# A four-stage image kernel on eight cores: the scan stage without GpSimd, with its denominators summed on TensorE

## Chip, cores, metric

One Trainium2 chip, 8 cores. Each core computes one image of the batch of 8 on its own; no core waits for another. The metric is device microseconds of the slowest core. The kernel before takes 409.3 us (median of 3 runs, 407.92 to 409.43).

## The reference, cut to what matters

The image has C = 96 channels of 32 x 32 = 1024 pixels (N). Four residual layers follow one another, each behind a group norm over 3 channels: attention, attention on sampled pixels, a mixing layer, a depthwise 13 x 13 convolution.

```
x = x + L0(gn(x))      # attention, 8 heads of 12
x = x + L1(gn(x))      # offsets, bilinear sampling, attention
x = x + L2(gn(x))      # mixing
x = x + L3(gn(x))      # depthwise 13x13 and 3x3, identity, each with batch norm
```

The mixing layer, in which most of the change lies:

```
k, v, r = Wk x, Wv x, sigmoid(Wr x)                 # C x N each
step t:  p = max(pp, u + k_t);  e1 = exp(pp - p);  e2 = exp(u + k_t - p)
         y_t = (e1*aa + e2*v_t) / (e1*bb + e2)
         p2 = max(pp + w, k_t); f1 = exp(pp + w - p2); f2 = exp(k_t - p2)
         aa, bb, pp = f1*aa + f2*v_t, f1*bb + f2, p2
h = r * (y forward + y backward) * 0.5
out_g = Wo (layer norm over channels of h);  y = leaky(bn(conv3x3(x)))
result = out_g * gamma_g + y * gamma_s
```

## The kernel before, in words

x stays in SBUF as 96 partitions x 1024. The stages are written engine by engine: each stage has a function tensor, scalar, vector, gpsimd and sync, and the order of the lines in it is the order of that engine's queue. All else is ordered by semaphores.

**First norm.** Norm.tensor (line 98) issues 9 zero matmuls (keep_clock), waits for the channel moments from VectorE, averages them over groups with a small matmul (line 101), and issues 8 more zero matmuls. In the first layer the function wait_group_avg stands ahead of it on TensorE's queue (line 1416): it waits for the memset of the zeros and for the load of the averaging matrix. So the zero matmuls too stand behind that load. Behind them come the waits for the weights (wait_weights, line 1420), three more zero matmuls, and the query and key products (line 334), which need the normalized x (line 432).

**Mixing stage** (rwkv, line 863), whole rows of 96 x 1024, for two directions d. TensorE makes the products with the weights k, v and r (line 928), subtracts running maxima with a matmul by minus the identity (line 934), does the 3 x 3 convolution as 9 taps in each of two halves (line 958) and, at the end, turns h (line 974) and turns the normalized result back (line 982), with 10 zero matmuls behind each. VectorE does the scans over pixels (line 1063: the peak, bb for the denominator, aa for the numerator, each in both directions), the products e1*bb and e1*aa (lines 1086 and 1088), the sums of the denominators (line 1091), the gate (line 1099), the common denominator (lines 1103 and 1106), the numerators across (lines 1111 and 1114), h by one Newton step (lines 1119 to 1121), the statistics of the layer norm (lines 1127 and 1130), its small steps for each half (lines 1135 to 1141), and the two additions to x (lines 1146 and 1151). ScalarE does the exponentials, the logarithm of the common denominator, and the two forms of the convolution's result. GpSimd does seven products and sums of whole rows (lines 1158 to 1170): the difference ahead of direction 1, f2*v and e2*v of both directions, the sums of both numerators, and the difference that makes the leaky form. SyncE issues the load of a table for the last stage.

PSUM is four regions of two banks each. Region 0 holds the peak's products and the argument of f2 of direction 1, then the small products, and last the result; region 2 holds the argument of e1 and e2 of direction 0, then the second half of the turned h; region 3 holds v, then the convolution.

**Last stage** (depthwise, line 1194) begins with the same norm: 4 zero matmuls, the group matmul behind VectorE's statistics of x (lines 76 to 79), 8 zero matmuls, 3 more, then the turning of the rows (line 1232).

Of the kernel before, what the change touches and what calls it, by code (L numbers as in the profile page):

```python
# [47 lines left out]
class Norm:  # L48
# [148 lines left out]
def attention(nc, tag, bufs, x, mean, rstd, ident, warm, copies, v_source, v_weights, proj, proj_bias, sems,  # L197
              norm=None, x_ready=None, qk_weights=None, q_scale=None, made=None, pair_ready=None, other=None):
# [3 lines left out]
    with ExitStack() as ctx:  # L202
# [58 lines left out]
        def tensor(pe):  # L261
# [64 lines left out]
            if here:  # L326
                do("tensor first", pe)
                norm.tensor(pe, ring[0][0:C, 0:2], pv[:])
# [529 lines left out]
WARM_TURN = 10  # L858
GATE_MAX = 1e30
# [3 lines left out]
def rwkv(nc, tag, bufs, x, mean, rstd, norm, x_ready, weights, const, eps, warm, cols, set_states, states, sems, prefetch):  # L863


    with ExitStack() as ctx:
# [17 lines left out]
        conv, conv_neg = sb("conv", [C, N]), sb("conv_neg", [C, N])  # L884
# [9 lines left out]
        ps_turned, ps_out = [regions[1], regions[2]], regions[0]  # L894

# [26 lines left out]
        def tensor(pe):  # L922
# [22 lines left out]

            pe.wait_ge(D["peak_done"][1], 1)
# [6 lines left out]
            pe.wait_ge(S["v_out"], 1)  # L953
            for i in range(HALVES):
                for t in range(9):
                    dy, dx = divmod(t, 3)
                    rows = xhat[:, i * H // 2 + dy:(i + 1) * H // 2 + dy, dx:dx + W]
                    ins = pe.matmul(ps_conv[0:C, i, :].rearrange("p (y x) -> p y x", x=W), weights["conv"][:, t, :], rows,  # L958
                                    start=(t == 0), stop=(t == 8))
            ins.then_inc(S["conv_done"], 1)  # L960

# [24 lines left out]
        def scalar(act):  # L986
# [20 lines left out]

            norm.scalar(act)
# [10 lines left out]
            weights_of_states(1)  # L1019
            weights_of_states(0)  # L1020
            act.wait_ge(S["r_done"], 1)
            act.activation(gate[:], whole(ps_r), ACT.Exp, scale=-1.0).then_inc(S["gate_done"], 1)

# [5 lines left out]
            for i in range(HALVES):  # L1029
# [5 lines left out]
            act.wait_ge(S["small_done"], 1)  # L1035
            act.activation(turn_mix[:, C:], ps_small[0:C, 0, 0:C], ACT.Copy).then_inc(S["turn_mix_done"], 1)
            act.activation(shift[:], ps_small[0:C, 1, 0:1], ACT.Copy, scale=cols["gamma_g"]).then_inc(S["shift_done"], 1)

            act.wait_ge(S["xhat_ready"], 1)
            act.wait_ge(S["shift_done"], 1)  # L1040
            act.activation(x[:], x[:], ACT.Identity, bias=shift[:]).then_inc(S["x_shifted"], 1)

            act.wait_ge(S["conv_done"], 1)
            act.activation(conv[:], whole(ps_conv), ACT.Relu, bias=cols["bn_b"], scale=cols["bn_scale"])
            act.activation(conv_neg[:], whole(ps_conv), ACT.Relu, bias=cols["leak_b"],
                           scale=cols["leak_scale"]).then_inc(S["conv_out"], 1)
            act.wait_ge(S["table_loaded"], 3)
            for i in range(HALVES):
                runs = slice(i * CHUNKS_HALF, (i + 1) * CHUNKS_HALF)
                act.wait_ge(S["var_done"], i + 1)  # L1050
                act.activation(std[:, runs], moments[:, runs, 1], ACT.Sqrt, bias=eps[:, 0:1]).then_inc(S["std_done"], 1)

        def vector(dve):
# [24 lines left out]
            for d in range(DIRECTIONS):  # L1078
# [3 lines left out]
            def summed(d):  # L1082

                dve.wait_ge(D["bb_done"][d], 1)
                dve.wait_ge(D["e1_done"][d], 1)
                dve.tensor_tensor(den[d][:], e1[d][:], before(bb, d), ALU.mult).then_inc(D["den_link"][d], 1)  # L1086
                dve.wait_ge(D["aa_done"][d], 1)
                dve.tensor_tensor(num[d][:], e1[d][:], before(aa, d), ALU.mult).then_inc(D["num_link"][d], 1)
                dve.wait_ge(D["e2_done"][d], 1)
                dve.wait_ge(D["den_link"][d], 1)  # L1090
                dve.tensor_tensor(den[d][:], den[d][:], e2[d][:], ALU.add).then_inc(D["den_done"][d], 1)  # L1091

            for d in range(DIRECTIONS):
                dve.wait_ge(D["f2v_done"][d], 1)
                scan(aa, d, f1[d][:], f2v[d][:], 0.0, ALU.mult, ALU.add).then_inc(D["aa_done"][d], 1)
            summed(1)
            summed(0)
# [3 lines left out]
            for d in range(DIRECTIONS):  # L1101
                dve.wait_ge(D["den_done"][d], 1)
            done(dve.tensor_tensor(common[:], den[0][:], den[1][:], ALU.mult))
            dve.wait_ge(S["gate_kept"], 1)
            for i in range(HALVES):
                dve.tensor_tensor(common[:, half(i)], gate[:, half(i)], common[:, half(i)], ALU.mult
                                  ).then_inc(S["common_done"], 1)

            for d in (1, 0):
                dve.wait_ge(D["num_done"][d], 1)  # L1110
                ins = dve.scalar_tensor_tensor(out=num[d][:], in0=num[d][:], scalar=-0.5, in1=den[1 - d][:], op0=ALU.mult,  # L1111
                                               op1=ALU.mult)
            done(ins)
# [10 lines left out]
            for i in range(HALVES):  # L1124
# [6 lines left out]
                ins.then_inc(S["var_done"], 1)  # L1131
            for i in range(HALVES):
                runs = slice(i * CHUNKS_HALF, (i + 1) * CHUNKS_HALF)
                dve.wait_ge(S["std_done"], i + 1)
                done(dve.reciprocal(scale[:, runs], std[:, runs]))
                dve.tensor_scalar(var[:, runs], moments[:, runs, 1], eps[:, 0:1], -0.5, ALU.add, ALU.mult)
                done(dve.tensor_tensor(square[:, runs], scale[:, runs], scale[:, runs], ALU.mult))
                done(dve.tensor_tensor(square[:, runs], square[:, runs], var[:, runs], ALU.mult))
                done(dve.scalar_tensor_tensor(out=scale[:, runs], in0=square[:, runs], scalar=1.5, in1=scale[:, runs],
                                              op0=ALU.add, op1=ALU.mult))  # L1140
# [3 lines left out]
            dve.wait_ge(S["leaky_done"], 1)  # L1144
            dve.wait_ge(S["x_shifted"], 1)
            dve.scalar_tensor_tensor(out=x[:], in0=conv[:], scalar=cols["gamma_s"], in1=x[:], op0=ALU.mult, op1=ALU.add
                                     ).then_inc(S["x_mixed"], 1)
# [6 lines left out]
        def gpsimd(pool):  # L1154
            set_states(pool)
            pool.wait_ge(S["ku_out"], 1)
            pool.wait_ge(D["peak_done"][1], 1)
            pool.tensor_tensor(ahead[:], before(peak, 1)[0:C], ku[:], ALU.subtract).then_inc(D["ahead_done"][1], 1)
            for d in range(DIRECTIONS):
                pool.wait_ge(S["v_out"], 1)  # L1160
                pool.wait_ge(D["f2_done"][d], 1)
                pool.tensor_tensor(f2v[d][:], f2[d][:], v[:], ALU.mult).then_inc(D["f2v_done"][d], 1)
            for d in (1, 0):
                pool.wait_ge(D["e2_done"][d], 1)
                pool.tensor_tensor(e2v[d][:], e2[d][:], v[:], ALU.mult).then_inc(D["e2v_done"][d], 1)
                pool.wait_ge(D["num_link"][d], 1)
                pool.wait_ge(D["e2v_done"][d], 1)
                pool.tensor_tensor(num[d][:], num[d][:], e2v[d][:], ALU.add).then_inc(D["num_done"][d], 1)
            pool.wait_ge(S["conv_out"], 1)
            pool.tensor_tensor(conv[:], conv[:], conv_neg[:], ALU.subtract).then_inc(S["leaky_done"], 1)  # L1170
# [136 lines left out]
def program(nc, t, out, scratch):  # L1307
    with ExitStack() as ctx:
# [249 lines left out]
        def put_taps(sp):  # L1558
# [9 lines left out]
            sems, norm=norm("l0", 0, 0), x_ready=[(s, DMA_INC) for s in x_in], qk_weights=qk_weights[0], q_scale=HEAD_DIM ** -0.5,  # L1568
# [4 lines left out]
                   "gpsimd first": fill_v_rows, "gpsimd": fill_stacks, "tensor first": wait_group_avg, "tensor": wait_weights,  # L1573
# [142 lines left out]
```

## Time and profile before

| | |
|---|---|
| median of three runs | 409.3 us |
| the profiled execution's own time | 410.19 us |
| its span (slowest core, core 0) | 408.3 us |
| the other cores' spans | 403.7 to 406.2 us |
| busy: PE, DVE, ACT, POOL | 87%, 77%, 51%, 18% of the span |
| first norm up to the first products | 0 to about 13 us |
| mixing stage up to the last norm's group matmul | 312.6 to 380.6 us |

PE is TensorE's matmul side, DVE VectorE, ACT ScalarE, POOL GpSimd. An fp32 matmul leaves two records (PE MATMUL). A line of the timeline says where it starts, how long it lasted, engine, line of the kernel, operation, output and inputs, how many are merged in it, and in brackets how long the engine was idle before it and what ended that.

### The profile page before, as it was taken

How to read it: one execution, taken by the hardware profiler on the slowest of the kernel's cores; microseconds unless marked ns; L12 is line 12 of the kernel's file. 1: busy time of each engine (PE TensorE's matmuls, PEld its weight loads, DVE VectorE, ACT ScalarE, POOL GpSimd, SP SyncE). 2: the span in 40 equal slices, each digit the busy share in tenths (PEclk: the TensorE clock that was granted, in tenths of full speed). 3: DMA queues.
4: the chain of work that ended last, by engine and by line, in shares of the span. 5: the costliest groups of instructions: out<-in, count | busy, mean ns of one | idle time of the engine just before them, and what ended most of it. 6: DMA issues, size and time to landing. Idle time of an engine off the chain costs nothing. (4 is left out here: it accounts for less than half of the span.)

```text
span 408.3 us, 7259 instructions; the slowest of 8 cores (403.7 to 408.3 us)
## 1 busy us (share of the span) xinstructions
PE 356.7 (87%) x2955; PEld 169.1 (41%) x2955; DVE 314.5 (77%) x561; ACT 207.5 (51%) x251; POOL 73.7 (18%) x87
## 2 busy tenths in 40 slices
PE   4999999999999999998999999999997899309893
PEld 1455333333333453564554333333333333106593
DVE  2676999999971538786768999999515799997892
ACT  1353678777777124302516787777772393062311
POOL 6950000000000000282000000000003095802000
PEclk9999999999999699999999999999997899757999
DMA  7198000000010010000980000000001999900001
GB/s 182 38 234 181 2 1 3 2 1 2 3 29 2 2 39 2 0 1 2 226 188 0 2 2 1 2 3 1 3 2 29 114 116 131 74 0 1 2 5 40
DMA packets 42657, 17.02 MB, mean 42 GB/s; under 512 B 38240, under 2 KB 39872, under 8 KB 42624
## 3 DMA queue, kind: packets, MB, share of 16 engines
q1 hardware_dynamic: 42288, 16.29, 24.7%
q8 instruction: 23, 0.38, 0.4%
q10 hardware_dynamic: 336, 0.27, 0.2%
q14 instruction: 10, 0.08, 0.1%
HBM read 6.96 MB, written 0.68 MB: 19 GB/s over the span
## 5 line engine op out<-in xcount | busy, mean ns | idle before, releaser
L447 DVE TENSOR_REDUCE l_maxima<-l_ring 128x1 f32<-128x512 f32 x256 | 163.0, 678 | 15.2 <-PE l_ring L287 13.8
L422 ACT ACTIVATE l_probs<-l_scores 128x1024 f32<-128x1024 f32 x128 | 131.3, 1026 | 59.2 <-PE l_scores L309 59.2
L321 PE MATMUL l_pv<-l_probs,v_ext_sb 128*32 128x256 f32 x1024 | 81.8, 391 | 4.5 <-ACT l_weighed L416 3.4
L287 PE MATMUL l_ring<-k_swapped_sb,q_swapped_sb 64*128 64x512 f32 x128 | 51.4, 461 | 0.0
L287 PE MATMUL l_ring<-k_stack_sb,q_stack_sb 64*128 64x512 f32 x128 | 50.3, 457 | 0.7 <-DVE k_stack_sb L441 0.7
L309 PE MATMUL l_scores<-q_swapped_sb,k_swapped_sb 64*128 64x512 f32 x128 | 49.3, 452 | 0.0
L309 PE MATMUL l_scores<-q_stack_sb,k_stack_sb 64*128 64x512 f32 x128 | 48.2, 448 | 0.0
L523 POOL TENSOR_TENSOR l_turned<-l_turned,l_inv 128x96 f32<-128x96 f32 x16 | 5.6, 350 | 221.5 <-DVE l_inv L478 221.5
L321 PEld LDWEIGHTS l_pv<-l_probs,v_ext_sb 128*32 128x32 f32 x1024 | 20.6, 107 | 49.0 <-ACT l_probs L422 45.1
L309 PEld LDWEIGHTS l_scores<-q_swapped_sb,k_swapped_sb 64*128 64x128 f32 x128 | 19.6, 184 | 26.9 <-issue 26.0
L309 PEld LDWEIGHTS l_scores<-q_stack_sb,k_stack_sb 64*128 64x128 f32 x128 | 19.3, 184 | 27.1 <-issue 26.4
L473 DVE STREAM_TRANSPOSE l_turned<-l_weighed 128x256 f32<-128x256 f32 x16 | 7.0, 437 | 23.8 <-ACT l_weighed L416 23.8
L287 PEld LDWEIGHTS l_ring<-k_stack_sb,q_stack_sb 64*128 64x128 f32 x128 | 20.0, 184 | 7.6 <-issue 5.5
L287 PEld LDWEIGHTS l_ring<-k_swapped_sb,q_swapped_sb 64*128 64x128 f32 x128 | 20.3, 184 | 3.1 <-issue 2.5
L974 PE MATMUL l_region<-l_turn_mix,l_h 96*128 96x192 f32 x16 | 5.5, 535 | 16.5 <-DVE l_h L1121 16.5
L835 POOL TENSOR_TENSOR samp_six<-samp_weighed 128x576 f32<-128x576 f32 x8 | 11.8, 1480 | 39.8 <-DVE samp_weighed L818 39.8
L692 PE MATMUL samp_samples<-img_sb,samp_wx 128*128 128x288 f32 x64 | 17.3, 415 | 0.7 <-DVE samp_weighed L818 0.5
L958 PE MATMUL l_region<-l_xhat_sb,w_conv_sb 128*96 128x512 f32 x36 | 15.6, 592 | 0.0
L1243 PE MATMUL l_psum<-rows_t_sb,toeplitz_sb 128*32 128x32 f32 x576 | 14.1, 256 | 1.2 <-issue 0.8
L1243 PEld LDWEIGHTS l_psum<-rows_t_sb,toeplitz_sb 128*32 128x32 f32 x576 | 13.6, 135 | 2.1 <-issue 2.1
L818 DVE TENSOR_TENSOR samp_weighed<-samp_samples,samp_wy 128x576 f32<-128x576 f32 x16 | 11.8, 752 | 3.2 <-PE samp_samples L692 3.0
L692 PEld LDWEIGHTS samp_samples<-img_sb,samp_wx 128*128 128x128 f32 x64 | 11.5, 189 | 6.6 <-issue 2.5
(253 smaller groups left out, 494.1 us busy)
## 6 DMA issues: line engine op xcount, KB each, us to landing
toeplitz_sb<-taps_rows SPq DMA_DIRECT2D x4, 1152.0 KB, 22.1
q_swapped_sb<-q_stack_sb SPq DMA_DIRECT2D x16, 256.0 KB, 5.4
k_swapped_sb<-k_stack_sb SPq DMA_DIRECT2D x16, 256.0 KB, 5.8
w_conv_sb<-conv SPq DMA_DIRECT2D x1, 432.0 KB, 7.5
x_quads_sb<-xhat_sb SPq DMA_DIRECT2D x4, 96.0 KB
out<-x_sb SPq DMA_DIRECT2D x2, 192.0 KB, 2.1
w_sb<-w SPq DMA_DIRECT2D x2, 144.0 KB, 5.1
proj_sb<-proj SPq DMA_DIRECT2D x8, 36.0 KB
```

The source lines that it names most:

```text
L287: pe.matmul(ring[r % RING][:], low_rows(0, h)[:, c * P:(c + 1) * P], low_rows(1, h)[:, half(i)], start=True, stop=True).then_inc(S["ring_f ...
L309: ins = pe.matmul(scores[u % 2][:, i, :], high_rows(1, h)[:, c * P:(c + 1) * P], high_rows(0, h)[:, half(i)], start=True, stop=True)
L321: ins = pe.matmul(pv[32 * j:32 * j + 32, 0:QUARTER], v_ext[:, c, h, :], probs[:, u % PROBS, j * QUARTER:(j + 1) * QUARTER], start=(c == 0) ...
L422: act.activation(probs[:, u % PROBS, :], scores[u % 2][:].rearrange("p i n -> p (i n)"), ACT.Exp).then_inc(S["exp_done"], 1)
L447: ins = dve.tensor_reduce(maxima[:, h % 2, c, i:i + 1], ring[r % RING][:], AX.X, ALU.max)
L473: dve.transpose(turned[h % 2][:], weighed[h % 2][:]).then_inc(S["pv_turned"], 1)
L523: pool.tensor_tensor(heads, heads, inv[h % 2][:].unsqueeze(2).broadcast_to([P, QUARTER // 32, HEAD_DIM]), ALU.mult).then_inc(S["divided"], 1)
L692: ins = pe.matmul(samples[two][:, g, 0:WINDOW * GROUP_DIM].rearrange("p (r c) -> p r c", c=GROUP_DIM), wx[:, t * P:(t + 1) * P], img[:, tw ...
L818: dve.tensor_tensor(weighed[t % 2][:, :, two * 2:two * 2 + 2].rearrange("p r g c -> p g r c"), samples[two][:, :, 0:WINDOW * GROUP_DIM].re ...
L835: pool.tensor_tensor(six[i][:], weighed[i][:, 0:WINDOW // 2], weighed[i][:, WINDOW // 2:], ALU.add).then_inc(S["six_done"], 1)
L958: ins = pe.matmul(ps_conv[0:C, i, :].rearrange("p (y x) -> p y x", x=W), weights["conv"][:, t, :], rows, start=(t == 0), stop=(t == 8))
L1243: ins = pe.matmul(batch(m)[32 * k:32 * k + 32, cc, :], toeplitz[:, 32 * k + c, s, :], rows_t[:, k, 4 * s:4 * s + H, c], start=(cc == 0 and ...
```

## The change

Three parts. GpSimd keeps only its memsets in the mixing stage: its products and sums go to VectorE, whose order there is rewritten, and the leaky form becomes one max operation on VectorE. The denominators are no longer added on VectorE: TensorE adds e2 and e1*bb in PSUM with identity matmuls, ScalarE copies the sum of direction 0 to SBUF, VectorE reads that of direction 1 from PSUM. The convolution's 18 taps stand in three places instead of one: two ahead of the argument of f2 of direction 1, one between the two sums, fifteen behind them. In the first norm the wait for the averaging matrix moves behind the nine zero matmuls. The layer norm's small steps are done once for both halves.

```diff
-    def tensor(self, pe, group, unused):
+    def tensor(self, pe, group, unused, group_avg_in=None):
         keep_clock(pe, self.warm, unused, self.warmth[0])
+        if group_avg_in is not None:
+            pe.wait_ge(*group_avg_in)
         pe.wait_ge(self.chan_done, self.turn + 1)
...
+EARLY_TAPS = 2
+        ps_den = [regions[2], regions[0]]
...
+            def convolve(first, last):
+                for n in range(first, last):
+                    i, t = divmod(n, 9)
...
+            def added(out, term, first):
+                for i in range(HALVES):
+                    ins = pe.matmul(out[0:C, i, :], const["ident"][0:C, 0:C], term[:, half(i)], start=first, stop=not first,
+                                    skip_group_check=True)
+                return ins
+            pe.wait_ge(S["v_out"], 1)
+            convolve(0, EARLY_TAPS)
             pe.wait_ge(D["peak_done"][1], 1)
...
-            pe.wait_ge(S["gate_done"], 1)
-            pe.wait_ge(D["e_link"][0], 2)
             pe.wait_ge(S["turn_mix_done"], 1)
             pe.wait_ge(S["shift_done"], 1)
+            for d in (1, 0):
+                pe.wait_ge(D["e2_done"][d], 1)
+                added(ps_den[d], e2[d], True)
+                pe.wait_ge(D["den_link"][d], 1)
+                added(ps_den[d], den[d], False).then_inc(D["den_done"][d], 1)
+                if d == 1:
+                    convolve(EARLY_TAPS, EARLY_TAPS + 1)
+            convolve(EARLY_TAPS + 1, HALVES * 9)
+            pe.wait_ge(S["gate_done"], 1)
```

On ScalarE the copies of turn_mix and shift go between the weights of direction 1 and 0, the shift of x goes behind the gate, the copy of den[0] behind that, and the convolution is taken once, in two halves:

```diff
+            def take_conv(i):
+                act.wait_ge(S["conv_done"], i + 1)
+                act.activation(conv[:, half(i)], ps_conv[0:C, i, :], ACT.Identity, bias=cols["bn_b"],
+                               scale=cols["bn_scale"]).then_inc(S["conv_out"], 1)
...
+            act.wait_ge(D["den_done"][0], 1)
+            act.activation(den[0][:], whole(ps_den[0]), ACT.Copy).then_inc(D["den_done"][0], 1)
...
-            for i in range(HALVES):
-                runs = slice(i * CHUNKS_HALF, (i + 1) * CHUNKS_HALF)
-                act.wait_ge(S["var_done"], i + 1)
-                act.activation(std[:, runs], moments[:, runs, 1], ACT.Sqrt, bias=eps[:, 0:1]).then_inc(S["std_done"], 1)
+            act.wait_ge(S["var_done"], HALVES)
+            act.activation(std[:], moments[:, :, 1], ACT.Sqrt, bias=eps[:, 0:1]).then_inc(S["std_done"], 1)
```

VectorE, behind the peaks (scan_bb also makes f2v, weigh_aa also makes e2v):

```diff
+            dve.wait_ge(S["ku_out"], 1)
+            dve.tensor_tensor(ahead[:], before(peak, 1)[0:C], ku[:], ALU.subtract).then_inc(D["ahead_done"][1], 1)
...
+            scan_bb(0)
+            scan_bb(1)
+            weigh_bb(1)
+            scan_aa(0)
+            weigh_bb(0)
+            scan_aa(1)
+            weigh_aa(1)
             dve.wait_ge(S["gate_done"], 1)
             dve.tensor_scalar(gate[:], gate[:], GATE_MAX, 1.0, ALU.min, ALU.add).then_inc(S["gate_kept"], 1)
+            dve.wait_ge(D["den_done"][1], 1)
             dve.wait_ge(S["gate_kept"], 1)
+            done(dve.tensor_tensor(common[:], whole(ps_den[1]), gate[:], ALU.mult))
+            dve.wait_ge(D["den_done"][0], 2)
+            for i in range(HALVES):
+                dve.tensor_tensor(common[:, half(i)], den[0][:, half(i)], common[:, half(i)], ALU.mult
                                   ).then_inc(S["common_done"], 1)
...
+            dve.tensor_tensor(num[1][:], num[1][:], e2v[1][:], ALU.add).then_inc(D["num_done"][1], 1)
+            dve.wait_ge(D["num_done"][1], 1)
+            dve.scalar_tensor_tensor(out=num[1][:], in0=num[1][:], scalar=-0.5, in1=den[0][:], op0=ALU.mult,
+                                     op1=ALU.mult).then_inc(D["num_link"][1], 1)
+            weigh_aa(0)
...
                 ins.then_inc(S["var_done"], 1)
+                if i == 0:
+                    dve.wait_ge(S["conv_out"], HALVES)
+                    dve.scalar_tensor_tensor(out=leaky[:], in0=conv[:], scalar=LEAK, in1=conv[:], op0=ALU.mult, op1=ALU.max
+                                             ).then_inc(S["leaky_done"], 1)
+                else:
+                    dve.wait_ge(S["leaky_done"], 1)
+                    dve.wait_ge(S["x_shifted"], 1)
+                    dve.scalar_tensor_tensor(out=x[:], in0=leaky[:], scalar=cols["gamma_s"], in1=x[:], op0=ALU.mult, op1=ALU.add
+                                             ).then_inc(S["x_mixed"], 1)
+            dve.wait_ge(S["std_done"], 1)
+            done(dve.reciprocal(scale[:], std[:]))
...
-        def wait_group_avg(pe):
+        def wait_warm(pe):
             pe.wait_ge(warm_set, 1)
-            pe.wait_ge(group_avg_in, DMA_INC)
```

## Rows read from the trace of the kernel before

**Rows 1.** The page: its head, and the clock line of the 40 slices.
```profile
span 408.3 us, 7259 instructions; the slowest of 8 cores (403.7 to 408.3 us)
PEclk9999999999999699999999999999997899757999
```

**Rows 2.** Timeline of core 0, first norm.
```profile
0.86 0.27 DVE L1411 MEMSET warm_sb<- 128x256 uint32 x1 [0.86 <-PEq L1710]
5.91 4.00 PE L142 MATMUL l_pv<-warm_sb 128*128 128x512 bf16 x9 [5.91 <-DMA consts_sb<-consts]
7.80 0.34 POOL L1482 COPY qk_weights_sb<-w_sb 128x192 f32<-128x192 f32 x1
10.11 0.15 DVE L83 COPY mean_sb<-l_ring 96x1 f32<-96x1 f32 x1 [3.64 <-PE l_ring L101]
11.52 1.27 DVE L432 TENSOR_SCALAR xhat_sb<-x_sb,mean_sb,rstd_sb 96x1024 f32<-96x1024 f32 x1
13.07 3.60 PE L334 MATMUL l_scores<-xhat_sb,qk_weights_sb 128*128 128x512 f32 x8
```

**Rows 3.** Timeline of core 4, the zero matmuls behind its first group matmul.
```profile
9.31 2.54 PE L142 MATMUL l_pv<-warm_sb 128*128 128x512 bf16 x11
```

**Rows 4.** Timeline of core 0, VectorE in the mixing stage.
```profile
316.34 0.81 DVE L1067 TENSOR_SCALAR l_xhat_sb<-x_sb,mean_sb,rstd_sb 96x1024 f32<-96x1024 f32 x1
...
323.87 2.27 DVE L1063 TENSOR_TENSOR_SCAN l_peak_sb<-vectors_sb,l_region 96x1024 f32<-96x1024 f32 x1
326.18 1.28 DVE L1076 SCALAR_TENSOR_TENSOR l_f<-l_peak_sb,vectors_sb 96x1024 f32<-96x1024 f32 x1
...
336.10 8.66 DVE L1063 TENSOR_TENSOR_SCAN l_aa_sb<-l_f,l_f2v 96x1024 f32<-96x1024 f32 x2
344.69 1.19 DVE L1086 TENSOR_TENSOR l_den<-l_e,l_bb_sb 96x1024 f32<-96x1024 f32 x1
345.81 1.21 DVE L1088 TENSOR_TENSOR l_num<-l_e,l_aa_sb 96x1024 f32<-96x1024 f32 x1
...
348.07 3.36 DVE L1086 TENSOR_TENSOR l_den<-l_e,l_bb_sb 96x1024 f32<-96x1024 f32 x1
...
355.77 2.82 DVE L1099 TENSOR_SCALAR l_gate<-l_gate 96x1024 f32<-96x1024 f32 x1
...
364.62 0.69 DVE L1119 TENSOR_TENSOR l_newton<-l_common,l_inverse 96x512 f32<-96x512 f32 x1
...
367.87 0.69 DVE L1121 SCALAR_TENSOR_TENSOR l_h<-l_newton,l_num 96x512 f32<-96x512 f32 x1
```

**Rows 5.** Timeline of core 0, GpSimd beside the second of line 1086.
```profile
347.09 3.26 POOL L1168 TENSOR_TENSOR l_num<-l_num,l_e2v 96x1024 f32<-96x1024 f32 x1 [4.47 <-DVE l_num L1088]
```

**Rows 6.** Timeline of core 0, ScalarE's last exponential and TensorE's convolution.
```profile
334.37 15.61 PE L958 MATMUL l_region<-l_xhat_sb,w_conv_sb 128*96 128x512 f32 x36
...
337.05 1.05 ACT L998 ACTIVATE l_e<-l_e 96x1024 f32<-96x1024 f32 x1
```

**Rows 7.** Chain that ended last, behind h: start, length (us), what.
```profile
366.77 5.47 PE l_region L974 x16
...
372.27 0.77 DVE l_stats L1127 x4
...
376.13 1.28 DVE x_sb L1146
...
377.43 1.41 DVE x_sb L1151 x2
...
380.58 0.33 PE l_psum L101 x2
```

**Rows 8.** Timeline of core 1, TensorE behind a short wait.
```profile
322.94 3.25 PE L934 MATMUL l_region<-l_peak_sb,consts_sb 128*96 128x512 f32 x4 [1.96 <-ACT l_ku L1015]
```

**Rows 9.** Windows of core 1: busy (count) PE, PEld, DVE, ACT, POOL; clock, DMA.
```profile
322.00:324.00 2.00, 1.05 (x2) 0.53 (x3) 1.15 (x2) 2.00 (x3) 1.12 (x1) 0.85 1.33 160
324.00:326.00 2.00, 2.00 (x4) 0.58 (x3) 2.00 (x1) 0.66 (x1) 2.00 (x2) 0.50 1.69 125
```

More of the change, by code:

```diff
@@ L197, in attention @@
 def attention(nc, tag, bufs, x, mean, rstd, ident, warm, copies, v_source, v_weights, proj, proj_bias, sems,
-              norm=None, x_ready=None, qk_weights=None, q_scale=None, made=None, pair_ready=None, other=None):
+              norm=None, x_ready=None, group_avg_in=None, qk_weights=None, q_scale=None, made=None, pair_ready=None, other=None):
     with ExitStack() as ctx:
@@ L327, in tensor @@
                 do("tensor first", pe)
-                norm.tensor(pe, ring[0][0:C, 0:2], pv[:])
+                norm.tensor(pe, ring[0][0:C, 0:2], pv[:], group_avg_in)
                 do("tensor", pe)
@@ L944, in tensor @@
             less(ps_f2[0], after(peak, 0)).then_inc(D["f2_arg"][0], 1)
+            def convolve(first, last):
+                for n in range(first, last):
+                    i, t = divmod(n, 9)
+                    dy, dx = divmod(t, 3)
+                    rows = xhat[:, i * H // 2 + dy:(i + 1) * H // 2 + dy, dx:dx + W]
+                    ins = pe.matmul(ps_conv[0:C, i, :].rearrange("p (y x) -> p y x", x=W), weights["conv"][:, t, :], rows,
+                                    start=(t == 0), stop=(t == 8), skip_group_check=True)
+                    if t == 8:
+                        ins.then_inc(S["conv_done"], 1)
+            def added(out, term, first):
[5 more added lines that the diff above has]
+            convolve(0, EARLY_TAPS)
             pe.wait_ge(D["peak_done"][1], 1)
@@ L952, in tensor @@
             product(ps_r, weights["r"]).then_inc(S["r_done"], 1)
-            pe.wait_ge(S["v_out"], 1)
-            for i in range(HALVES):
[L955 to L960, printed above, removed]
             pe.wait_ge(D["f2_done"][1], 1)
@@ L1081, in vector, with scan_aa, weigh_bb @@
                 scan(bb, d, f1[d][:], f2[d][:], 0.0, ALU.mult, ALU.add).then_inc(D["bb_done"][d], 1)
-            def summed(d):
+                dve.wait_ge(S["v_out"], 1)
+                dve.tensor_tensor(f2v[d][:], f2[d][:], v[:], ALU.mult).then_inc(D["f2v_done"][d], 1)
+            def scan_aa(d):
+                dve.wait_ge(D["f2v_done"][d], 1)
+                scan(aa, d, f1[d][:], f2v[d][:], 0.0, ALU.mult, ALU.add).then_inc(D["aa_done"][d], 1)
+            def weigh_bb(d):
                 dve.wait_ge(D["bb_done"][d], 1)
@@ L1089, in summed @@
                 dve.wait_ge(D["e2_done"][d], 1)
[L1090 to L1097, printed above, removed]
+                dve.tensor_tensor(e2v[d][:], e2[d][:], v[:], ALU.mult).then_inc(D["e2v_done"][d], 1)
@@ L1114, in vector @@
+            dve.wait_ge(D["e2v_done"][0], 1)
+            dve.tensor_tensor(num[0][:], num[0][:], e2v[0][:], ALU.add).then_inc(D["num_done"][0], 1)
+            dve.wait_ge(D["num_done"][0], 1)
+            done(dve.scalar_tensor_tensor(out=num[0][:], in0=num[0][:], scalar=-0.5, in1=whole(ps_den[1]), op0=ALU.mult,
+                                          op1=ALU.mult))
+            dve.wait_ge(D["num_link"][1], 2)
             done(dve.tensor_tensor(num[0][:], num[0][:], num[1][:], ALU.add))
@@ L1131, in vector @@
                 ins.then_inc(S["var_done"], 1)
+                if i == 0:
[9 more added lines that the diff above has]
+            done(dve.reciprocal(scale[:], std[:]))
+            dve.tensor_scalar(var[:], moments[:, :, 1], eps[:, 0:1], -0.5, ALU.add, ALU.mult)
+            done(dve.tensor_tensor(square[:], scale[:], scale[:], ALU.mult))
+            done(dve.tensor_tensor(square[:], square[:], var[:], ALU.mult))
+            done(dve.scalar_tensor_tensor(out=scale[:], in0=square[:], scalar=1.5, in1=scale[:],
+                                          op0=ALU.add, op1=ALU.mult))
             for i in range(HALVES):
                 runs = slice(i * CHUNKS_HALF, (i + 1) * CHUNKS_HALF)
[L1134 to L1140, printed above, removed]
                 dve.tensor_tensor(normed[:, runs].rearrange("p (b c) n -> p b c n", b=2), turned_chunks(i)[:, :, :, C:],
@@ L1155, in gpsimd @@
             set_states(pool)
[L1156 to L1170, printed above, removed]
         def sync(sp):
```

44 lines of the change are left out of this document (16 added, 28 removed).

## The prediction, made before the changed kernel ran

> **What bounds the kernel now.** I read the head of the page first: core 0 sets the time with 408.3 us, the others end up to 4.6 us earlier, and an image per core means that a gain counts only as far as the then slowest core has it [rows 1]. Then the two stretches that the diff touches, in the timeline, and for the second one the chain of waits.
>
> In the first norm the reader should see who waits for whom. The zeros are set at 1.13, yet nine zero matmuls start at 5.91, when the averaging matrix has landed, and take 4.00, so 0.44 each, the price at the lower of the two clock levels. VectorE's mean waits 3.64 for the group matmul: the moments were there at 10.11 - 3.64 = 6.47, and TensorE was still working off zeros. The products start at 13.07, 0.28 behind the normalized x (11.52 + 1.27) [rows 2]. So this stretch is bound by zeros that started late.
>
> In the mixing stage the chain runs almost wholly over VectorE until h, then over TensorE's turning at half clock, then VectorE [rows 7]. What to see in VectorE's rows is one operation with two prices: line 1086 takes 1.19 the first time and 3.36 the second time, same shape, same source [rows 4]. Between them GpSimd began its sum at 347.09 and held on until 350.35; the second line 1086, begun at 348.07, ended at 351.43, 1.08 behind it [rows 5]. That is one operation waiting until the other is done and then taking its own time. The two aa scans took 8.66 together, 4.33 each, against 2.27 for a peak scan with GpSimd idle, and the gate took 2.82 against 0.81 for a tensor_scalar of the same size [rows 4]. So about 2 us of each such operation is waiting for GpSimd.
>
> The Trainium skill says the same of ports: "SBUF — State Buffer", section "Who interferes with whom", has VectorE with two SBUF inputs and a reading GpSimd operation exclude each other for a whole instruction. By a shared bandwidth instead, GpSimd's work moved to VectorE would cost VectorE's own time and return only part of the 2 us; the rows above fit the exclusion.
>
> **Part 1, VectorE up to h.** Durations for it: a scan 2.28 (bounds 2.27 and 4.33; I take the former, as GpSimd reads nothing now); a tensor_tensor 1.12 where the next doesn't need it (345.81 - 344.69), 1.24 where it does; scalar_tensor_tensor 1.20 (its 1.28 less the same overlap); the gate 0.73 (0.81 likewise; bound above 2.82) [rows 4]. Line 1076 of direction 1 starts at 326.18, so VectorE is free at 327.4, as before. Behind it the new order holds: 13 whole tensor_tensors (ahead; f2v, e1*bb, e1*aa, e2v and the numerator's sum twice each; common; the last sum), 4 of them with a dependent behind: 13 x 1.12 + 4 x 0.12 = 15.0. Four scans: 9.1. Two scalar_tensor_tensors: 2.4. The gate 0.7. Two halves of common: 1.2. Sum 28.4, so line 1119 starts at 355.8 to 356.0, against 364.62 [rows 4]. **Gain 8.6**, if no wait lies in it.
>
> The waits that could. ScalarE: e2 of direction 0 ended at 338.1 [rows 6]; two small copies put in ahead of it and the wait for the small products move it to about 339.3. TensorE: one 36-record convolution took 15.61, so 0.434 a record [rows 6]. Its records behind 334.37 are now: two small products (about 0.5), a wait for ScalarE's two copies until about 335.5, e2 and e1*bb of direction 1 (four records each, 3.5, done at 339.0), one tap (339.9), e2 and e1*bb of direction 0 (3.5, done at 343.4). VectorE reads the first sum at 345.1 and needs the copy of the second, ready at 344.4, at 346.4: covered by 6 and by 2 us. If TensorE ran 2 us later than this, each further us would be on the path. Fifteen taps follow, 30 x 0.434 = 13.0, done at 356.4; the first half of h is there at about 358.0, a cover of 1.6 us. The two early taps fill TensorE's wait of 1.96 ahead of line 934, 1.73 of it: nothing [rows 6, 8]. The logarithm and exponential are made between 347 and 351, needed at 356. The table load of SyncE's queue is untouched. Behind h GpSimd has only memsets.
>
> **Part 2, behind h.** VectorE ends h at 360.0 (before at 368.56, from 367.87 + 0.69 [rows 4]). Before, the turning at 1.2 GHz lasted until 372.24 and the statistics began then [rows 7]. Now TensorE comes straight from the taps: at 2.4 GHz the turning's 16 records take half, 2.7, so the first half is turned when VectorE is free. VectorE's own list is then the bound: statistics of one half 1.17, leaky 1.2, second statistics 1.17, x with leaky 1.2, small steps once instead of twice, 1.8 (372.27 to 376.13 less the second chain's 0.9 and the first statistics' 1.17) [rows 7]. That is 6.5, so 366.5, and 0.5 for the transposes: line 1151 starts at 367.0 against 377.43. From there to the group matmul it is 3.15 (380.58 - 377.43) [rows 7], so 370.2; TensorE has 14 zero matmuls in that stretch, 3.2 at 0.23 each [rows 3], and comes to the same. **Gain up to there 10.4** at full clock, of which 8.6 is Part 1.
>
> But TensorE now has holes in which it had none: about 1.7 us between the last tap and h, and about 2.5 us between the ten zeros behind the turning (done at 363.7) and the first transpose at 366.2. What such a hole does can be read in core 1: TensorE idled for 1.96 ahead of line 934, and the granted clock was 0.85 in that stretch and 0.50 in the next, while the four records took 3.25 instead of the 1.74 that 0.434 a record would make [rows 8, 9]. Five of eight cores show that at this place, three don't. So with two holes, one longer, I take it that the clock falls in the slowest core at least once, probably twice. Price: turning late by 0.5 to 1.1; and of the 14 zeros ahead of the group matmul some 8 at 0.44 instead of 0.23, 1.7. Together 2.2. The bounds are 0 (no fall) and 14 x 0.21 + 1.1 + 0.7 for the transposes, 4.7. **Gain of the mixing stage 8.2**, bounds 5.7 and 10.4, perhaps 0.4 more where a scan costs less than 2.28.
>
> The Trainium skill, "TensorE: Matmul & The Clock Gate", section "Part 1: The HAM clock gate (the "warmup" mystery)", states that the clock follows recent activity and that the phase at which activity is judged is free-running. The five to three above agree with that. By it no fixed number of zeros is sure to hold the clock.
>
> **Part 3, first norm.** Zeros start at 1.2 and end at 1.2 + 4.0 = 5.2, ahead of the matrix (5.91) and of the moments (6.47). The group matmul is done at about 6.9, VectorE takes 2.68 from there (10.11 to 12.79), or 2.2 with xhat at 0.81, so x is normalized at 9.1 to 9.6 [rows 2, 4]. What is late next: the weights, copied at 8.14 by GpSimd [rows 2], and eleven zeros. If these run at the upper level they take 2.54, until 9.4 [rows 3]; the gain is 3.4. If they run at the lower one, as zeros at 5.91 did, they take 11 x 0.44 = 4.9, until 11.7, and some products are slow too: gain 1.4, or 0.6 with these. Which it is hangs on whether 4 us of zeros, a hole of 1.3 and the next zeros bring the clock up; in core 4 the clock came up within the first nine, in core 0 not. The slowest of eight cores is likelier to be one with bad luck: I take **2.0**, bounds 0.6 and 3.4. Everything behind it in the attention moves as a block; its stacks and copies lie on engines that were waiting for the same products.
>
> **Sum.** 8.2 + 2.0 = 10.2. The profiled execution took 410.19 (1.9 outside its span), so 400.0 for it; the median stood 0.9 lower, so 399.1 on the median's scale.
>
> **Rivals.**
>
> A, the clock holds in the mixing stage, and the norm gives its 2: 12.4, so 396.9; with 3.4 in the norm 395.5. For it: three cores of eight kept the clock in the hole of 1.96. Against: the new hole is longer. Chance 0.22.
>
> B, the sums on TensorE become the bound. Place: den_done of direction 0, or the last tap. If the clock falls during the sums, or ScalarE's two copies are late, TensorE loses up to 4 us at places with 2 and 1.6 us of cover, so 2 to 2.4 reach the path. Against: TensorE has no hole over 0.6 between 318 and 356. Price 2.4 on top of the forecast: 401.5. Chance 0.10.
>
> C, the first norm gives nothing that lasts: the slowest core has zeros and products at the lower level, or a later wait of the attention takes it back. 8.2 alone: 401.1. Against: each core's mean waits for the group matmul. Chance 0.13.
>
> D, slower. The long durations are VectorE's own price in this stage (by the loads that run until about 353, or by two SBUF inputs), and GpSimd isn't their cause. Then four scans cost 2.1 more each and the 11 tensor_tensors put on or kept on VectorE ahead of line 1114 2.2 more each, 32.6 together: 432. It decides from the point where 10.2 of these 32.6 are real, about a third; then the time is 409. Against: the short line 1086 ran under the same loads at 1.19, and the gate was long when the loads had ended. Chance 0.04.
>
> The Trainium skill's page named above ("SBUF — State Buffer", same section) states that transfers don't contend with a compute engine; the 1.19 agrees with it.
>
> E, the change doesn't do what it says: no part of it is work that could be optimized away or merged, and the zeros are only moved. I give it 0.01, at 409.
>
> **How the numbers follow.** Forecast 0.50, A 0.22, B 0.10, C 0.13, D 0.04, E 0.01. The forecast's own spread comes from 5.7 to 10.4 and 0.6 to 3.4, at the ends 403.0 and 395.5; B and C lie inside. So 395.3 to 403.0; what is left out is D, E and the two corners, under 2 in 10. About 0.5%, 2 us, is what a measurement of this kernel tells from no change: faster 0.94, same 0.02, slower 0.04.
>
> **What would show it.** Right: GpSimd has no reading operation between 327 and 372 of the old times; the four scans of bb and aa at 2.2 to 2.3, lines for e1*bb at 1.2; VectorE without a wait between the first bb scan and the Newton step; Newton 8 to 9 us earlier against the start of the stage; the clock line with a short dip around the turning and the last norm; the first products at 9.5 to 11.5. Wrong: VectorE waiting for den_done (B); scans over 3 us (D); the group matmul of the last stage 10 us earlier with the clock at 1.00 throughout (A); first products near 13 (C).

## The result and the profile after

The changed kernel takes 397.19 us (median of 4 runs, 397.04 to 397.27) against 409.37 for the kernel before: ratio 0.971, 95% interval 0.968 to 0.973. The forecast was 399.1, in a range of 395.3 to 403.0. The profiled execution took 397.27 with a span of 395.5 in core 7; the other cores ended at 392.5 to 395.2. A few runs that the chip disturbed are left out of all comparisons.

The page after, its head and the clock line, which answer to [rows 1]:

```profile
span 395.5 us, 7280 instructions; the slowest of 8 cores (392.5 to 395.5 us)
PEclk9999999999999699999999999999999699996999
```

The long low stretch of the clock at 347 to 378 us (7, 5, 7 in three slices before) is gone; one dip is left there, the last 6 of the line, at about 356 to 363 us. The 6 ahead of it is the start of the mixing stage, at about 308 to 315 us, where 7 and 8 stood before. The first 6, at about 128 to 138 us, stood in the line before too; it comes up again at the end.

VectorE in the mixing stage, timeline of core 7, answers to [rows 4]:

```profile
322.60 1.28 DVE L1100 SCALAR_TENSOR_TENSOR l_f<-l_peak_sb,vectors_sb 96x1024 f32<-96x1024 f32 x1
323.80 1.21 DVE L1104 TENSOR_TENSOR l_ahead<-l_peak_sb,l_ku 96x1024 f32<-96x1024 f32 x1
324.94 2.28 DVE L1087 TENSOR_TENSOR_SCAN l_bb_sb<-l_f 96x1024 f32<-96x1024 f32 x1
...
336.02 2.28 DVE L1087 TENSOR_TENSOR_SCAN l_aa_sb<-l_f,l_f2v 96x1024 f32<-96x1024 f32 x1
...
340.62 0.68 DVE L1136 TENSOR_SCALAR l_gate<-l_gate 96x1024 f32<-96x1024 f32 x1
341.40 1.22 DVE L1140 TENSOR_TENSOR l_common<-l_region,l_gate 96x1024 f32<-96x1024 f32 x1
...
352.47 0.69 DVE L1164 TENSOR_TENSOR l_newton<-l_common,l_inverse 96x512 f32<-96x512 f32 x1
```

No line up to the Newton step carries idle time in brackets. A scan takes 2.28 (it was 4.33), the gate 0.68 (it was 2.82). From the start of f1's argument to the Newton step it is 352.47 - 322.60 = 29.87 us; before, 364.62 - 326.18 = 38.44 [rows 4]. That is 8.57 less, and the same within 0.03 in each of the eight cores.

TensorE behind the last tap, timeline and windows of core 5 (start:end, length, busy of each engine with counts, clock, transfers), answer to [rows 7]:

```profile
354.15 4.76 PE L996 MATMUL l_region<-l_turn_mix,l_h 96*128 96x192 f32 x16 [2.08 <-DVE l_h L1166]
358.70 3.96 PE L144 MATMUL l_region<-warm_sb 128*128 128x512 bf16 x10
362.77 1.11 PE L1004 MATMUL l_region<-consts_sb,l_normed 128*96 128x128 f32 x8
363.71 2.32 PE L144 MATMUL l_region<-warm_sb 128*128 128x512 bf16 x10
```
```profile
352.00:354.00 2.00, 0.07 (x1) 0.00 (x0) 1.97 (x4) 0.78 (x1) 0.00 (x0) 1.00 0.00 0
354.00:356.00 2.00, 1.85 (x9) 1.43 (x9) 1.89 (x3) 0.00 (x0) 0.02 (x1) 0.80 0.00 0
...
358.00:360.00 2.00, 2.00 (x7) 1.01 (x7) 1.37 (x9) 0.00 (x0) 0.00 (x0) 0.50 0.00 0
360.00:362.00 2.00, 2.00 (x6) 0.74 (x5) 1.90 (x8) 0.30 (x1) 0.00 (x0) 0.50 0.00 0
362.00:364.00 2.00, 1.89 (x13) 1.12 (x12) 1.62 (x4) 0.00 (x0) 0.00 (x0) 1.00 0.00 0
```

TensorE waited 2.08 for h, the clock fell to 1.2 GHz during the turning, and the ten zero matmuls behind it took 3.96 instead of 2.32. So they reached to the first transpose: the second hole, which the prediction counted on, wasn't there. By the next zeros the clock was up. It is so in six of the eight cores (a hole of 0.25 at most). In cores 0 and 3 the clock fell earlier in the turning and was up again before the zeros, which took 2.32; there the second hole was left, and the clock held in it (core 3):

```profile
356.92 2.32 PE L144 MATMUL l_region<-warm_sb 128*128 128x512 bf16 x10
360.95 1.11 PE L1004 MATMUL l_region<-consts_sb,l_normed 128*96 128x128 f32 x8 [1.71 <-DVE l_normed L1195]
```

All eight cores show one fall, between 352.7 and 356.4, and none a second up to the last norm.

From the start of f1's argument to the mean of the last norm (line 83) it was 54.77 us before in seven cores (54.59 in the eighth) and is 44.92 to 44.94 in six now, 44.69 in cores 0 and 3. The mixing stage gained 9.85.

The first norm, timelines of core 7 and of core 5, answer to [rows 2]:

```profile
1.19 3.72 PE L144 MATMUL l_pv<-warm_sb 128*128 128x512 bf16 x9 [1.19 <-DVE warm_sb L1446]
6.10 0.30 PE L103 MATMUL l_ring<-gn_moments_sb,consts_sb 96*96 96x2 f32 x2 [1.19 <-DVE gn_moments_sb L79]
6.26 2.53 PE L144 MATMUL l_pv<-warm_sb 128*128 128x512 bf16 x11
```
```profile
6.84 0.45 PE L103 MATMUL l_ring<-gn_moments_sb,consts_sb 96*96 96x2 f32 x2 [1.63 <-DVE gn_moments_sb L79]
7.15 4.15 PE L144 MATMUL l_pv<-warm_sb 128*128 128x512 bf16 x11
11.13 1.45 PE L336 MATMUL l_scores<-xhat_sb,qk_weights_sb 128*128 128x512 f32 x3
```

The group matmul now waits for VectorE's moments. Behind it the eleven zeros took 2.53 in core 7 and 4.15 in core 5. In cores 2, 5 and 6 the products began at 10.7 to 11.1, in the other five at 9.2 to 9.8; before, at 11.3 to 13.1. The clock level is read from the durations here (0.44 a zero matmul at the lower level, 0.23 at the higher): the granted clock of the windows says 1.00 in core 5 from 1 to 11 us, where the zeros took 0.38 to 0.45 each on average.

### The profile page after: what moved, and what is told of

Read it like the earlier page. It is cut to its first block and busy times, and to the rows that moved or that the text cites. A ratio compares the mean times of both kernels' runs of the same rounds, so it can differ in the third digit from the quotient of the medians.

```text
span 395.5 us, 7280 instructions; the slowest of 8 cores (392.5 to 395.5 us)
## 1 busy us (share of the span) xinstructions
PE 363.1 (92%) x2971; PEld 170.3 (43%) x2971; DVE 307.1 (78%) x562; ACT 207.5 (52%) x251; POOL 46.6 (12%) x79
## 5 line engine op out<-in xcount | busy, mean ns | idle before, releaser
L144 PE MATMUL l_region<-warm_sb 128*128 128x512 bf16 x32 | 11.9, 539 | 2.9 <-PEq L1359 2.9
```

The costliest lines, as they stand in the source:

```text
L144: pe.matmul(bank, warm[:, 0:P], warm[:], start=True, stop=True)
```

## The experiments

Each was run beside the kernel before on the same chip. "Newton" is the time from f1's argument to the Newton step, "mean" that to the last norm's mean, both in the profiled execution: 38.44 and 54.77 before, 29.87 and 44.93 in the changed kernel.

**The two halves of the change.**

`norm_only`, the kernel before with the wait moved:

```diff
         keep_clock(pe, self.warm, unused, self.warmth[0])
+        if group_avg_in is not None:
+            pe.wait_ge(*group_avg_in)
```

> The kernel before with nothing but the first-norm part: the wait for the averaging matrix behind the nine zero matmuls. Theory (first norm worth 2.0 us in the slowest core): 407.3 us against 409.3, first products between 9.2 and 11.2 by core, line 1119 of the mixing stage as far from its start as before. Rival C (nothing of it lasts to the end): 409.0 to 409.6, with the first products earlier and the next stage's start not.

`mix_only`, the changed kernel with it moved back:

```diff
         def wait_warm(pe):
             pe.wait_ge(warm_set, 1)
+            pe.wait_ge(group_avg_in, DMA_INC)
```

> The changed kernel with the first-norm part undone, so the mixing stage's part alone. Theory (mixing stage worth 9.8 to 10.1): 399.2 us. Rival C: 397.2, as the changed kernel, because the first norm gave nothing. In core 0 or whichever core loads last the first products come at about 13 again.

Measured: 407.08 (ratio 0.996, 0.994 to 0.997) and 399.19 (0.976, 0.974 to 0.978). The norm is worth 1.97 put in and 2.00 taken out, the mixing stage 9.9. They add up; rival C falls.

**Was it GpSimd?** `pool_out` takes the kernel before and only moves GpSimd's operations to VectorE. They are eight (the part ahead says seven, but names eight: one difference, two f2*v, two e2*v, two sums, one difference):

```diff
                 scan(bb, d, f1[d][:], f2[d][:], 0.0, ALU.mult, ALU.add).then_inc(D["bb_done"][d], 1)
+                dve.tensor_tensor(f2v[d][:], f2[d][:], v[:], ALU.mult).then_inc(D["f2v_done"][d], 1)
...
                 dve.tensor_tensor(den[d][:], den[d][:], e2[d][:], ALU.add).then_inc(D["den_done"][d], 1)
+                dve.tensor_tensor(e2v[d][:], e2[d][:], v[:], ALU.mult).then_inc(D["e2v_done"][d], 1)
...
+                dve.tensor_tensor(num[d][:], num[d][:], e2v[d][:], ALU.add).then_inc(D["num_done"][d], 1)
...
+            dve.tensor_tensor(conv[:], conv[:], conv_neg[:], ALU.subtract).then_inc(S["leaky_done"], 1)
```

> The kernel before with only GpSimd's seven products and sums moved to VectorE, in the same order of the rest: denominators still added on VectorE, convolution in one block, two forms of the leaky, two small chains, first norm as before. Theory (each VectorE operation beside GpSimd waited for it; alone a scan takes 2.2 and a tensor_tensor 1.12): VectorE's list up to the Newton step is the changed kernel's 29.9 plus the two sums of the denominators, 2.3; with the leaky difference 1.2 behind h the stage gains 9.8 - 2.3 - 1.2 = 6.3, so 402.8 us (401.5 to 404). Rival D (the long durations are VectorE's own): scans stay at 4.4, 415 or more. Rival (what pays is TensorE's sums and the new order, and GpSimd did its share beside for free): 409 or above.

Measured: 404.28 (0.988, 0.985 to 0.991). That is 1.5 above the 402.8 expected and outside its range of 401.5 to 404. Newton is 31.78, 6.66 shorter than before and 1.9 longer than in the changed kernel (2.3 expected); a scan takes 2.28. Mean is 49.36, so the stage gained 5.4, not 6.3. The 0.9 was an error of my sum behind h: the leaky difference and the two small chains stand there one behind the other,

```profile
365.88 0.17 DVE L1143 RECIPROCAL l_scale<-l_std 128x4 f32<-128x4 f32 x1
...
367.28 1.21 DVE L1153 TENSOR_TENSOR l_conv<-l_conv,l_conv_neg 96x1024 f32<-96x1024 f32 x1
368.53 1.28 DVE L1156 SCALAR_TENSOR_TENSOR x_sb<-l_conv,vectors_sb,x_sb 96x1024 f32<-96x1024 f32 x1
```

(timeline of core 4), and I had not counted that the changed kernel also saved a chain and part of the turning. So eight operations more on VectorE made the kernel 5 us faster.

`pool_reads` adds four idle products on GpSimd to the changed kernel, `pool_writes` ten memsets, at the same place:

```diff
+            pool.wait_ge(D["f2_done"][0], 1)
+            pool.wait_ge(S["v_out"], 1)
+            for n in range(4):
+                pool.tensor_tensor(beside[:], f2[0][:], v[:], ALU.mult).then_inc(S["beside_done"], 1)
...
+            pool.wait_ge(D["f2_done"][0], 1)
+            for n in range(10):
+                pool.memset(beside[:], 0.0).then_inc(S["beside_done"], 1)
```

> The changed kernel with four idle products added on GpSimd (96x1024, two inputs in SBUF, into a tile that nobody reads), from the point at which f2 of direction 0 is there. Theory (a reading GpSimd operation and a VectorE operation with two SBUF inputs exclude each other for their whole length): VectorE waits for each of the four for its own 2.2 us, those it meets are recorded at 3.3 to 4.4, Newton step up to 8.8 later, 404 to 406 us. Rival (the long durations before came from order or loads, not from GpSimd): 397.2 us, with scans at 2.28.

> The changed kernel with ten memsets of a 96x1024 tile added on GpSimd from the same point, so about as many microseconds of GpSimd, but nothing that it reads. Theory (only reads exclude): at most one operation of the gate's kind is touched, 397.2 us, scans at 2.28. Rival (any GpSimd access excludes): 404 or more.

Measured: 405.2 (0.991, 0.987 to 0.994) and 397.19 (0.969, 0.966 to 0.973). With the products, timeline of core 0:

```profile
322.96 4.45 DVE L1088 TENSOR_TENSOR_SCAN l_bb_sb<-l_f 96x1024 f32<-96x1024 f32 x1
327.33 3.31 DVE L1112 TENSOR_TENSOR l_f2v<-l_f,l_v 96x1024 f32<-96x1024 f32 x1
330.57 4.43 DVE L1088 TENSOR_TENSOR_SCAN l_bb_sb<-l_f 96x1024 f32<-96x1024 f32 x1
334.93 3.30 DVE L1112 TENSOR_TENSOR l_f2v<-l_f,l_v 96x1024 f32<-96x1024 f32 x1
338.15 1.21 DVE L1121 TENSOR_TENSOR l_den<-l_e,l_bb_sb 96x1024 f32<-96x1024 f32 x1
339.29 2.28 DVE L1088 TENSOR_TENSOR_SCAN l_aa_sb<-l_f,l_f2v 96x1024 f32<-96x1024 f32 x1
```
```profile
322.72 14.42 POOL L1210 TENSOR_TENSOR l_beside<-l_f,l_v 96x1024 f32<-96x1024 f32 x4 [11.94 <-ACT l_f L1029]
```

Four of VectorE's operations, each beside one of GpSimd's, have the two long prices of before; the next, with GpSimd idle, the short ones. Newton is 38.41 in six cores: 8.54 for four operations, 2.13 each. In cores 1 and 7 it is 0.8 to 0.9 more, because there VectorE also waited 0.79 and 0.93 for the copy of the sum of direction 0, the place of rival B. With ten memsets Newton stays 29.87 (core 5):

```profile
325.55 9.99 POOL L1209 MEMSET l_beside<- 96x1024 f32 x10 [12.40 <-ACT l_f L1029]
325.81 2.28 DVE L1088 TENSOR_TENSOR_SCAN l_bb_sb<-l_f 96x1024 f32<-96x1024 f32 x1
```

The scans and products beside 9.99 us of memsets have the short prices. Rival D falls.

**What do the sums on TensorE bring, and how near are they to being the bound?** `sums_dve` has the sums on VectorE, no copy by ScalarE and the last sixteen taps in one block:

```diff
-                added(ps_den[d], e2[d], True)
...
-                added(ps_den[d], den[d], False).then_inc(D["den_done"][d], 1)
...
-            act.activation(den[0][:], whole(ps_den[0]), ACT.Copy).then_inc(D["den_done"][0], 1)
...
+                dve.tensor_tensor(den[d][:], den[d][:], e2[d][:], ALU.add).then_inc(D["den_done"][d], 1)
```

> The changed kernel with the denominators' sums back on VectorE (two tensor_tensors of whole rows), no identity matmuls, no copy of the sum by ScalarE, and sixteen taps in one block. Theory (VectorE alone bounds the stretch): 2 x 1.12 more on VectorE, 399.4 us; with TensorE idle some 9 us ahead of h the clock is down for the whole turning, up to 0.5 more. Rival (the sums on TensorE give back what they save, by waits of VectorE for them): 397.2 or less.

Measured: 399.32 (0.975, 0.973 to 0.977), 2.1 slower than the changed kernel. Newton 31.96 (2.08 more), mean 47.7 (2.8 more). The 0.7 between the two is the turning, which ran at 1.2 GHz throughout behind an idle time of 10.99 (core 0):

```profile
355.74 5.46 PE L989 MATMUL l_region<-l_turn_mix,l_h 96*128 96x192 f32 x16 [10.99 <-DVE l_h L1160]
```

`taps7` puts seven taps between the two sums:

```diff
                 if d == 1:
-                    convolve(EARLY_TAPS, EARLY_TAPS + 1)
-            convolve(EARLY_TAPS + 1, HALVES * 9)
+                    convolve(EARLY_TAPS, EARLY_TAPS + 7)
+            convolve(EARLY_TAPS + 7, HALVES * 9)
```

> The changed kernel with seven taps instead of one between the two sums on TensorE, so the sum of direction 0 comes 6 x 0.867 = 5.2 us later; all else the same. In the changed kernel ScalarE's copy of it ended 1.9 us ahead of VectorE's need. Theory (cover 1.9, beyond it every microsecond is on the path, rival B of the prediction): 3.3 us more, 400.5. If the cover were larger or the stretch bound by something else: 397.2.

Measured: 400.42 (0.977, 0.975 to 0.980). Newton is 33.20, 3.33 more, and the wait stands where it should (timeline of core 5):

```profile
345.58 1.29 DVE L1143 TENSOR_TENSOR l_common<-l_den,l_common 96x512 f32<-96x512 f32 x2 [3.37 <-ACT l_den L1058]
```

So the cover of the second sum is 5.2 - 3.3 = 1.9 us; rival B is real, and it stayed 1.9 us away.

**What does the clock cost?** `zeros_h` fills the hole ahead of the turning (WARM_H is 8):

```diff
             pe.wait_ge(S["gate_done"], 1)
+            keep_clock(pe, warm, ps_turned[0][:, 0, :], WARM_H)
```

> The changed kernel with 8 zero matmuls between the last tap and the turning of h, where TensorE idled 2.1 us and the granted clock fell on every core. Theory (that hole alone drops the clock, and its price is what VectorE waits for the second turned half, 0.4 to 0.8 us): clock at 1.00 through the turning, 396.6. Rival (my prediction's second hole: with the turning fast, the ten zeros behind it end early, the idle time ahead of the first transpose grows to 2.5 us and the clock falls there, slowing the 14 zeros ahead of the last group matmul): 397.5 to 399.

Measured: 398.1 (0.973, 0.971 to 0.975), 0.9 above the changed kernel's median, not below it as expected; the intervals overlap, and the expectation's rival, a fall in the second hole, is what happened. The stage tells it clearly: mean is 44.02 in two cores, whose clock held throughout, and 45.57 to 45.69 in six, where it fell in the second hole (core 5):

```profile
362.97 1.45 PE L1006 MATMUL l_region<-consts_sb,l_normed 128*96 128x128 f32 x8 [2.14 <-DVE l_normed L1197]
364.21 3.71 PE L144 MATMUL l_region<-warm_sb 128*128 128x512 bf16 x10
```

So the first hole costs 44.93 - 44.02 = 0.9, the second, if the first is filled, 1.6. Filling one hole moved the fall to a dearer place.

A hole of this length doesn't lower the clock every time. Five kernels have this stretch unchanged (the changed kernel twice, `mix_only`, `pool_writes` and `zeros12`), so 40 cores with the hole of 2.08. In 35 the clock fell at the turning; in five it held there and also in the second hole, and mean is 44.02 as with the holes filled (core 1 of `zeros12`):

```profile
352.27 1.54 PE L996 MATMUL l_region<-l_turn_mix,l_h 96*128 96x192 f32 x8 [2.08 <-DVE l_h L1166]
359.99 1.11 PE L1004 MATMUL l_region<-consts_sb,l_normed 128*96 128x128 f32 x8 [2.15 <-DVE l_normed L1195]
```

What decides between the two is not shown.

`zeros12` has 12 zeros instead of 9 in the first norm, `zeros_all` these, the 8 ahead of the turning and 18 instead of 10 behind it (WARM_TURNED), `zeros14_all` 14 in the norm; `changed_again` is the changed kernel beside it:

```diff
-WARM_NORM = ((9, 8), (7, 8), (4, 8), (4, 8))
+WARM_NORM = ((12, 8), (7, 8), (4, 8), (4, 8))
...
-            keep_clock(pe, warm, ps_out[:, 0, :], WARM_TURN)
+            keep_clock(pe, warm, ps_out[:, 0, :], WARM_TURNED)
```

> The changed kernel with 12 instead of 9 zero matmuls ahead of the first group matmul. In the changed kernel the nine end at 5.2 and TensorE idles until about 6.9; in three of eight cores the clock was still at its lower level behind that and the products began at 10.7 to 11.1 instead of 9.2 to 9.8. Theory (the hole puts the rise of the clock off): twelve at 0.43 end at 6.3, nearly no hole, more cores have products before 10, 0.5 to 1.3 us less: 396.2. Rival (the rise depends on when the zeros began, not on the hole): 397.2, the same mix of early and late cores.

> The changed kernel with all three holes of TensorE filled: 12 zero matmuls in the first norm, 8 between the last tap and the turning of h, 18 instead of 10 behind the turning. With the 8 alone the clock held through the turning but fell in six of eight cores in the hole ahead of the first transpose, and the time was not better. Theory (holes of about 2 us drop the clock, filled ones don't): granted clock 1.00 from 320 to the end on all cores, both gains together, 395.8 to 396.2. Rival (zeros that run past the data's arrival cost what they save): 396.6, as with 12 zeros in the norm alone.

> The kernel with all three holes filled, and 14 instead of 12 zero matmuls in the first norm. With 12 one core whose x landed late still had a hole of 2.2 us and its products at 11.6. Theory (that core sets the time): 14 zeros end at 6.0 to 7.2, no core after 10.5, 395.5 to 396.3 us. Rival (in cores whose clock stays low the zeros now outlast the moments by 0.5 to 1, which costs what the others gain): 396.9.

> The changed kernel as it is, beside the one with the zeros, to tell half a per cent: 397.2 us. If filled holes are worth anything the other is 0.5 to 1.5 us below it; if not, both are the same.

Measured: 396.6 (0.969, 0.967 to 0.971), 396.91 (0.968, 0.965 to 0.971), 396.32 (0.968, 0.965 to 0.970) and 397.01 (0.969, 0.966 to 0.971). In both kernels with all holes filled mean is 44.00 to 44.03 in all eight cores, 0.9 less than in the changed kernel, and the clock stays at 1.00 through the stretch (core 5 of `zeros_all`):

```profile
354.00:358.00 4.00, 4.00 (x22) 2.30 (x21) 3.93 (x17) 0.30 (x1) 0.35 (x2) 1.00 0.01 4
358.00:362.00 4.00, 3.58 (x21) 1.93 (x20) 3.51 (x10) 0.00 (x0) 0.00 (x0) 1.00 0.00 0
```

The median is 0.1 to 0.9 below the changed kernel's, inside the intervals, and that of `zeros_all` is above the 395.8 to 396.2 expected. 0.9 us in the stage is shown; that the kernel is faster isn't. With 12 zeros all eight cores of `zeros12` had their products by 10.0, but in `zeros_all` core 0, whose moments came late, idled 2.17 all the same, since its twelve zeros had got the higher clock and were done early:

```profile
1.19 4.07 PE L144 MATMUL l_pv<-warm_sb 128*128 128x512 bf16 x12 [1.19 <-DVE warm_sb L1448]
7.43 0.45 PE L103 MATMUL l_ring<-gn_moments_sb,consts_sb 96*96 96x2 f32 x2 [2.17 <-DVE gn_moments_sb L79]
7.74 3.98 PE L144 MATMUL l_pv<-warm_sb 128*128 128x512 bf16 x11
```

Its span was 394.9, the others' 391.1 to 393.7: one core's bad luck takes back what seven had gained. But late products are not all of it: with 14 zeros they began in every core by 10.3, as expected, and the slowest core still took 394.5.

## Why the prediction was right, and where a term was off

**Part 1, VectorE up to h: right.** Forecast 8.6, measured 8.57. The list of operations by their undisturbed prices was the whole of it, and the covers held: the sum of direction 0 was ready 1.9 us early (2 forecast).

**Part 2, the price of the clock: the step that was mis-sized.** The forecast had the clock fall "at least once, probably twice", took 2.2 for it and got 8.2 for the stage. The stage gained 9.85. Undisturbed it is 54.77 - 44.02 = 10.75, where 10.4 was forecast (0.35 of the miss), and the fall cost 0.9 instead of 2.2 (1.3 of it). The mechanism was as stated for the first hole: 2.08 us ahead of h, and the clock fell, in all eight cores of this execution and in 35 of 40 in all. What I missed is that the two holes aren't independent: zeros at 1.2 GHz take 3.96 instead of 2.32 and so fill the hole behind them, in six of the eight cores; in the other two a hole of 1.71 was left and the clock held. The 1.7 that I added for slow zeros is a right price, 1.6 in `zeros_h`, for something that these traces show only where the first hole is closed.

**Part 3, the first norm: the size right, the reason for it only in part.** 2.0 forecast, 1.97 and 2.00 measured. The two cases are there side by side: zeros at the higher level in five cores, at the lower in three (4.15 to 4.22 for eleven; 4.9 was the estimate, since the clock rose on the way). The weights were late next in core 0, where the zeros waited 1.15 for them, and in two cores of `norm_only` (1.55 and 1.40). But I took 2.0, between 0.6 and 3.4, because the slowest core would be one with slow zeros, and in the profiled execution it is not: core 7 had fast zeros and its products at 9.52, 3.55 earlier than core 0 before. That 2.0 is what the medians give was in part luck.

**The sum.** 10.2 forecast, 12.2 measured on the medians; the stage's 9.85 instead of 8.2 is 1.65 of the 2.0 missed. In spans: core 0 before against core 7 after is 408.3 - 395.5 = 12.8, of which 9.85 is the stage; 3.58 the earlier start of f1's argument (326.18 against 322.60), as much as the earlier products; less 0.6 in the last stage, 27.98 instead of 27.35 from the mean to the end, whose cause stays open.

**The rivals.** A is not what happened, though its time, 396.9, is nearest: the clock fell. B was the right place with the right cover, and not reached. C was refuted by `norm_only` and `mix_only`, D by `pool_reads` and `pool_writes`, and E by all of these, as each part moved the time.

The Trainium skill's rule of exclusion ("SBUF — State Buffer", section "Who interferes with whom") holds with these numbers: each reading GpSimd operation cost VectorE 2.13, and memsets, which only write, nothing. So does its sentence that transfers don't contend with a compute engine: the short prices, 2.28 for a scan, were measured in core 7 while 108 to 136 GB/s were moving (322 to 350 us).

**What each part is worth**, by the stage's lengths (mean): GpSimd's work on VectorE 5.4 (54.77 to 49.36), with 1.2 for the leaky difference behind h already taken off; the sums on TensorE 2.8 (47.71 to 44.93), of it 2.1 before the Newton step and 0.7 because half the turning then ran at the higher clock; the rest, 1.65 (49.36 to 47.71), lies behind the Newton step: the single leaky pass at a place where VectorE waited for the turning, and one small chain instead of two. I did not take these two apart.

## What to carry to other kernels

An engine at 18% can be the reason why another at 77% is slow. Where one operation of VectorE has two durations for one shape, look which GpSimd operation ran beside the long one: here each product given to GpSimd to relieve VectorE cost it about 2.1 us, where doing it itself costs 1.1. And price TensorE's idle holes together, not one by one: here the clock that fell in the first mostly closed the second, and closing the first by hand moved the fall to where it cost more.

## What the runs showed that I had not expected

The zero matmuls that keep the clock up defeat themselves when they succeed early: at the higher clock they take half the time and leave the hole that they were counted to fill, 2.17 us in core 0 of `zeros_all` and 2.14 in `zeros_h`. A fixed count fits one clock level only.

The stage's lengths are the same in eight cores to 0.03 us wherever the clock is the same (29.86 to 29.89 for Newton in eight kernels), while the kernel's time scatters by 1 to 2 us. In the changed kernel's profiled execution two things ahead of the stage go with that scatter: f1's argument starts at 319.9 to 320.5 in the three cores with early first products and no low clock from 120 to 160 us, at 321.7 to 322.3 in the three with late products, and at 322.6 and 322.8 in cores 1 and 7, with early products but a clock of 0.91 from 120 to 160 (as in core 0 before). What lowers the clock there was not tested. For half a microsecond the length of a stage in each core tells more than the median of the kernel.
